# Attention with modulated norm: the start-up stage redistributed over GpSimd, ScalarE and TensorE

**Profile.** The page is one execution under the profiler, slowest core; times in us unless marked ns, Lnnn a source line. Parts: engine busy times, 40 slices in busy tenths (PEclk is TensorE's granted clock), DMA queues, the critical chain, the costliest instruction groups (busy, mean ns, idle before and its releaser), DMA issues.

```text
span 285.4 us, 5087 instructions; the slowest of 8 cores (284.1 to 285.4 us)
## 1 busy us (share of the span) xinstructions
PE 267.3 (94%) x1427; PEld 226.5 (79%) x1427; DVE 208.5 (73%) x384; ACT 178.0 (62%) x226; POOL 86.5 (30%) x113
## 2 busy tenths in 40 slices
PE   1497999989999999999999999999999999998986
PEld 1285789978878888888888888888888899996766
DVE  4587865686878668868888888889888544566871
ACT  2676665555665675576556766666666677754661
POOL 5268576760000000000000699999500000000210
PEclk9999999999999999999999999999999999999999
DMA  5950000000000000000039100000000000000000
GB/s 154 240 105 3 0 0 2 0 4 0 0 2 1 0 2 1 0 2 0 0 92 288 65 0 3 0 0 3 1 0 2 1 0 2 0 3 0 0 5 20
DMA packets 3875, 7.16 MB, mean 25 GB/s; under 512 B 620, under 2 KB 2440, under 8 KB 3464
## 3 DMA queue, kind: packets, MB, share of 16 engines
q1 hardware_dynamic: 3848, 6.84, 8.7%
HBM read 6.69 MB, written 0.13 MB: 24 GB/s over the span
## 4 chain that ended last, share of the span: by engine, by line
PE 87%; DMA 3%; DVE 3%; issue 3%; ACT 2%; SPq 1%; DVEq 0%; ACTq 0%
PE psum L1179 11%; PE psum L1314 10%; PE psum L1313 10%; PE psum L1315 10%; PE psum L1345 10%; PE psum L1346 10%; PE psum L1355 10%; DMA wk<-wk_dram 3%; PE psum L1108 3%; PE psum L1253 2%; PE psum L1096 2%; PE psum L1102 1%; DVE max_parts L842 1%; PE psum L1241 1%; PE psum L1430 1%
## 5 line engine op out<-in xcount | busy, mean ns | idle before, releaser
L842 DVE TENSOR_REDUCE max_parts<-psum 128x1 f32<-128x512 f32 x128 | 86.7, 689 | 33.9 <-PE psum L1179 31.1
L667 ACT ACTIVATE probs<-psum 128x1024 f32<-128x1024 f32 x63 | 64.8, 1028 | 63.9 <-PE psum L1315 62.6
L356 DVE TENSOR_TENSOR p_low<-probs,p_high 128x1024 fp32r<-128x1024 f32 x58 | 74.8, 1289 | 10.3 <-ACT p_high L672 9.5
L672 ACT CAST p_high<-probs 128x1024 fp32r<-128x1024 f32 x63 | 66.3, 1053 | 8.8
L1313 PE MATMUL psum<-q_high,zt_high 128*128 128x512 f32 (+1 forms) x160 | 59.8, 373 | 0.0
L1314 PE MATMUL psum<-q_low,zt_high 128*128 128x512 f32 (+1 forms) x160 | 55.7, 348 | 0.0
L1315 PE MATMUL psum<-q_high,zt_low 128*128 128x512 f32 (+1 forms) x160 | 55.6, 348 | 0.0
L1345 PE MATMUL psum<-p_high,zv_high 128*128 128x512 f32 (+1 forms) x160 | 53.4, 347 | 0.0
L1346 PE MATMUL psum<-p_high,zv_low 128*128 128x512 f32 (+1 forms) x160 | 53.4, 347 | 0.0
L1179 PE MATMUL psum<-zt_high,q_high 128*128 128x512 f32 x128 | 51.0, 401 | 1.7 <-DVE max_parts L842 1.3
L1355 PE MATMUL psum<-p_low,zv_high 128*128 128x512 f32 (+1 forms) x160 | 40.4, 350 | 0.0
(11 more groups left out here) (146 smaller groups left out, 287.6 us busy)
## 6 DMA issues: line engine op xcount, KB each, us to landing
w<-w_dram SPq DMA_DIRECT2D x3, 1024.0 KB, 10.7
x<-x_dram SPq DMA_DIRECT2D x4, 256.0 KB, 4.0
wv<-wv_dram SPq DMA_DIRECT2D x1, 512.0 KB, 11.0
wout_pairs<-wout_dram SPq DMA_DIRECT2D x2, 256.0 KB, 9.7
wmod<-wmod_dram SPq DMA_DIRECT2D x1, 256.0 KB, 8.8
wk<-wk_dram SPq DMA_DIRECT2D x1, 256.0 KB, 9.4
wq_t<-wq_t_dram SPq DMA_DIRECT2D x1, 256.0 KB, 10.1
wk<-wk_dram SPq DMA_DIRECT2D x1, 192.0 KB, 8.6
```

The costliest lines, as they stand in the source:

```text
L356: engine.tensor_tensor(p_low[:, s % SLOTS, :], probs[:, s % 2, :], p_high[:, s % SLOTS, :].bitcast(F32), ALU.subtract).then_inc(low_ok[by], 1)
L667: act.activation(probs[:, s % 2, :], psum[:, SCORE + 2 * (s % 2):SCORE + 2 * (s % 2) + 2, :] .rearrange("p a n -> p (a n)"), ACT.Exp, scal ...
L672: act.copy(p_high[:, s % SLOTS, :], probs[:, s % 2, :]).then_inc(high_ok, 1)
L842: dve.tensor_reduce(max_parts[:, g % 2, n:n + 1], aux_bank(work), AX_X, ALU.max).then_inc(aux_taken, 1)
```

**Old kernel.**

| | us |
|---|---|
| median of 3 runs | 287.02 (286.91 to 287.13) |
| profiled execution, its own time | 286.95 |
| its span, slowest core | 285.4 (cores 284.1 to 285.4) |
| PE busy in the span | 267.3 (94%) |
| DVE busy | 208.5 (73%) |
| ACT busy | 178.0 (62%) |
| POOL busy | 86.5 (30%) |

**Task.**

```python
mod = (silu(c) @ wmod).reshape(1, 6, 1, -1)            # sa, ca, ga, sb, cb, gb
ga, gb = (2 * (g >= 0) - 1) * maximum(abs(g), 0.25)    # for each of the two gates
h = layernorm(x) * (1 + ca) + sa                       # x: 1 x 2048 x 128
x = x + ga * attention(h, W_qkv, W_out)                # 16 heads of 64, softmax over 2048 keys
h = layernorm(x) * (1 + cb) + sb
x = x + gb * experts(h, Wg, W1, W2, W3)                # 8 experts, top 2, hidden 256
```

**Modification.** In the start-up stage: the SiLU of `c` is made from ScalarE's exponential and three VectorE steps, so that one activation table serves the stage; the Newton step and the shift of each chunk go to GpSimd, in six steps; of each four tiles GpSimd and ScalarE normalise two each (of the last four VectorE one); the low parts of the keys are no longer staged and subtracted, but `zv_low`, now made per chunk, is turned on TensorE and copied by ScalarE; the maxima units are placed between the later chunks; TensorE runs products whose results nothing reads (`keep_busy`) in its first two waits; the order of the products changes; eight instead of nine maxima units stand before step 0; the first score product of a half takes `q_low`, and the wait for the maxima stands behind it.

```diff
-START_UNITS = UNITS_H + 1
-UNITS_BY_STEP = [3] + [4] * 5 + [3] * 2 + [2] * (STEPS - 8)
+START_UNITS = UNITS_H
+UNITS_BY_STEP = [4] * 6 + [3] * 2 + [2] * (STEPS - 8)
-NORM_BY = [["dve", "pool", "pool", "pool"]] * (KEY_CHUNKS - 1) + [["dve", "dve", "pool", "pool"]]
+NORM_BY = [["pool", "pool", "act", "act"]] * (KEY_CHUNKS - 1) + [["dve", "pool", "act", "act"]]
-START_AUX = (AUX, AUX + 1, START_FILLS["q0"])
+START_AUX = (AUX, AUX + 1)
+IDLE_BANK, IDLE_WORK = START_FILLS["z3"], (11, 5)
 # sync: wq_pairs(0) is issued ahead of rows_in(1)
 # GpSimd
+            def chunk_root(n):
+                tiles = slice(4 * n, 4 * n + 4)
+                r, w, v, minus = (a[:, tiles] for a in (rstd, newton, half_var, shift))
+                pool.wait_ge(half_ok, n + 1)
+                pool.wait_ge(root_ok, n + 1)
+                pool.tensor_tensor(w, r, r, ALU.mult).then_inc(chunk_steps, 1)
+                pool.tensor_scalar(minus, mv[:, tiles, 0], -1.0, None, ALU.mult).then_inc(chunk_steps, 1)
+                pool.wait_ge(chunk_steps, CHUNK_OPS * n + 1)
+                pool.tensor_tensor(w, w, v, ALU.mult).then_inc(chunk_steps, 1)
...
+            def values_low(n):
+                tiles = slice(4 * n, 4 * n + 4)
+                pool.wait_ge(zv_high_ok, n + 1)
+                pool.tensor_tensor(zv_low[:, tiles, :], z_aug[:, tiles, :], zv_high[:, tiles, :].bitcast(F32), ALU.subtract
+                                   ).then_inc(zv_low_ok, 1)
+            chunk_root(0)
+            normalise(0)
+            chunk_root(1)
+            normalise(1)
+            values_low(0)
+            chunk_root(2)
+            normalise(2)
+            chunk_root(3)
+            normalise(3)
+            for n in range(1, KEY_CHUNKS):
+                values_low(n)
 # ScalarE
-            act.activation(silu_c[:, 1:2], silu_c[:, 0:1], ACT.Silu).then_inc(silu_c_ok, 1)
+            act.activation(silu_c[:, 1:2], silu_c[:, 0:1], ACT.Exp, scale=-1.0).then_inc(exp_c_ok, 1)
+            def normalise(n):
+                act.wait_ge(chunk_steps, CHUNK_OPS * (n + 1))
+                for t in [t for t in norm_tiles["act"] if t // 4 == n]:
+                    act.activation(z_aug[:, t, 1:P], x[:, t, 1:P], ACT.Identity, bias=shift[:, t:t + 1], scale=rstd[:, t:t + 1]
+                                   ).then_inc(normed["act"], 1)
+            def turned_lows(n):
+                act.copy(zt_low[:, BANK * n:BANK * (n + 1)], filled_by(f"low{n}")).then_inc(act_took, 1)
...
+                if s == 0:
+                    turned_lows(2)
+                    turned_lows(3)
 # VectorE
             for u in range(START_UNITS):
+                if u == 2:
+                    dve.wait_ge(chunk_steps, CHUNK_OPS * KEY_CHUNKS - 1)
+                    for t in norm_tiles["dve"]:
+                        normalise(z_aug, t, x, slice(1, P)).then_inc(normed["dve"], 1)
                 maximum(u)
 # TensorE
+            def keep_busy(times):
+                for _ in range(times):
+                    pe.matmul(psum[:, IDLE_BANK, 0:P], ident[:, :], ones[:, :], start=True, stop=True)
+            def turn_lows(n):
+                bank = fill(f"low{n}")
+                pe.wait_ge(zv_low_ok, n + 1)
+                for t in range(4 * n, 4 * n + 4):
+                    ins = pe.transpose(bank[:, P * (t % 4):P * (t % 4 + 1)], zv_low[:, t, :].bitcast(F32), ident[:, :])
+                ins.then_inc(filled, 1)
...
+            maximum(0)
+            maximum(1)
+            turn_tokens(2)
+            maximum(2)
+            maximum(3)
+            bank = fill("bk0")
+            pe.wait_ge(wk_in[1], 16)
+            scaled_weights(bank, range(1, 4), wk, cmat_k).then_inc(filled, 1)
+            maximum(4)
+            turn_tokens(3)
...
+            maximum(5)
+            turn_lows(0)
+            maximum(6)
+            maximum(7)
+            start_queries(1)
+            turn_lows(1)
+            turn_maxima(0)
             later_modulation()
...
-                    pe.matmul(bank, zt_high[:, keys], step_queries(q_high, s), start=True, stop=False)
-                    pe.matmul(bank, zt_high[:, keys], step_queries(q_low, s), start=False, stop=False)
+                    pe.matmul(bank, zt_high[:, keys], step_queries(q_low, s), start=True, stop=False)
+                    if g == 0 and n == 0 and t % (STEPS_G // 2) == 0:
+                        pe.wait_ge(neg_ok, t // (STEPS_G // 2) + 1)
+                    pe.matmul(bank, zt_high[:, keys], step_queries(q_high, s), start=False, stop=False)
...
+                if s == 0:
+                    for k in (2, 3):
+                        turn_lows(k)
```

More of the change, by code:

```diff
@@ L55 @@
 NEVER = -3.0e38
-CHUNK_ROOT_STEPS, ROOT_STEPS = 4, 3
+CHUNK_OPS, ROOT_STEPS = 6, 3
 LAG = 2
@@ L183, in build_program @@
         silu_c_ok, c_wide_ok = sem("silu_c_ok"), sem("c_wide_ok")
-        stats_ok, mv_ok, log_ok, root_ok, root_steps = (
-            sem(n) for n in ("stats_ok", "mv_ok", "log_ok", "root_ok", "root_steps"))
+        stats_ok, mv_ok, log_ok, root_ok, half_ok, chunk_steps, root_steps = (
+            sem(n) for n in ("stats_ok", "mv_ok", "log_ok", "root_ok", "half_ok", "chunk_steps", "root_steps"))
+        exp_c_ok, silu_steps = sem("exp_c_ok"), sem("silu_steps")
         shift_ok = sem("shift_ok")
         norm_own = sem("norm_own")
-        normed = {by: sem(f"norm_{by}") for by in ("dve", "pool")}
+        normed = {by: sem(f"norm_{by}") for by in ("dve", "pool", "act")}
         y_ok = sem("y_ok")
@@ L392, in _ @@
             wk_pairs(0)
+            wq_pairs(0)
             rows_in(1)
-            wq_pairs(0)
             rows_in(2)
@@ L442, in _ @@
             pool.memset(wout_pairs[:, :, :], 0.0).then_inc(consts, 1)
[L445 to L454, removed]
@@ L457, in _ @@
-            pool.wait_ge(zv_high_ok, 1)
-            pool.tensor_tensor(zv_low[:, :, :], z_aug[:, :, :], zv_high[:, :, :].bitcast(F32), ALU.subtract
-                               ).then_inc(zv_low_ok, 1)
+            def chunk_root(n):
[7 more added lines that the diff above has]
+                pool.tensor_tensor(w, w, v, ALU.mult).then_inc(chunk_steps, 1)
+                pool.wait_ge(chunk_steps, CHUNK_OPS * n + 3)
+                pool.tensor_scalar(w, w, 1.5, None, ALU.add).then_inc(chunk_steps, 1)
+                pool.wait_ge(chunk_steps, CHUNK_OPS * n + 4)
+                pool.tensor_tensor(r, r, w, ALU.mult).then_inc(chunk_steps, 1)
+                pool.wait_ge(chunk_steps, CHUNK_OPS * n + 5)
+                pool.tensor_tensor(minus, minus, r, ALU.mult).then_inc(chunk_steps, 1)
@@ new lines, in normalise @@
+            def normalise(n):
+                pool.wait_ge(chunk_steps, CHUNK_OPS * (n + 1))
+                for t in [t for t in norm_tiles["pool"] if t // 4 == n]:
+                    pool.tensor_scalar(z_aug[:, t, 1:P], x[:, t, 1:P], rstd[:, t:t + 1], shift[:, t:t + 1], ALU.mult, ALU.add
+                                       ).then_inc(normed["pool"], 1)
+            def values_low(n):
[3 more added lines that the diff above has]
+                                   ).then_inc(zv_low_ok, 1)
@@ L487, in _ @@
             pool.wait_ge(wout_in, 32)
-            pool.wait_ge(zv_low_ok, 1)
+            pool.wait_ge(zv_low_ok, KEY_CHUNKS)
             for h in range(2):
@@ L554, in start_queries, with modulation @@
                 act.copy(q_high[:, BANK * g:BANK * (g + 1)], filled_by(f"q{g}")).then_inc(act_took, 1)
[L557 to L565, removed]
+            def modulation():
+                bank = filled_by("mods")
+                act.copy(mods[:, 0:1], bank[:, 0:1])
+                act.add(mods[:, 1:2], bank[:, 1:2], 1.0).then_inc(mods_ok, 1)
+                act.wait_ge(mods_ok, 1)
+                act.wait_ge(consts, 5)
+                act.activation(cmat_k[:, :], spread[:, :], ACT.Copy, scale=mods[:, 1:2]).then_inc(act_took, 1)
+                act.wait_ge(act_took, 1)
+                act.copy(cmat_v[:, 1:P], cmat_k[:, 1:P])
+                act.copy(cmat_v[:, 0:1], mods[:, 0:1]).then_inc(cmat_ok, 1)
             def inverse_root(n, tiles):
@@ L575, in chunk_root, with normalise, turned_tokens @@
                 inverse_root(n + 1, slice(4 * n, 4 * n + 4))
-            act.preload_act_table_set("natural_log_exp_and_others")
+            def normalise(n):
+                act.wait_ge(chunk_steps, CHUNK_OPS * (n + 1))
+                for t in [t for t in norm_tiles["act"] if t // 4 == n]:
+                    act.activation(z_aug[:, t, 1:P], x[:, t, 1:P], ACT.Identity, bias=shift[:, t:t + 1], scale=rstd[:, t:t + 1]
+                                   ).then_inc(normed["act"], 1)
+            def turned_tokens(n):
+                act.copy(zt_high[:, BANK * n:BANK * (n + 1)], filled_by(f"z{n}")).then_inc(act_took, 1)
@@ new lines, in turned_lows, with values_high, later_modulation @@
+            def turned_lows(n):
+                act.copy(zt_low[:, BANK * n:BANK * (n + 1)], filled_by(f"low{n}")).then_inc(act_took, 1)
```

(142 more changed lines are left out.)

27 lines of the change are left out of this document (6 added, 21 removed).

**Forecast.** No single engine was taken as full in the first 28 us; later TensorE mostly is, so its early gains set the end. Minus 2.5, plus 1.9, minus 1.0, a moved maximum 0.2: about 1.5 us less, 285.4 us, range 283.6 to 287.3.

**After the run.** New time over old: 1.0351, so slower.

The change makes the kernel slower: 296.83 us (296.74 to 298.6) against 287.07 us (286.91 to 287.67) on the same chip, ratio 1.0351 over all these runs, 95% interval 1.0309 to 1.0392. In a few executions of any of these kernels, the kernel before among them, one die runs slower at a lower granted clock (287.02 us became 320.29 us); these slow runs are left out of every time given here. The profiled execution took 296.9 us; its slowest core spans 295.4 us, 10.0 us more than before.

A forecast was written before the change was run, and what follows sets the result against it.

The forecast's parts named there:

- That GpSimd starts near 7.3 us and is done with the last roots near 19 us: Start-up: GpSimd as new gate, per 512 tokens six steps of 0.3 us, two tiles at 0.55 us, plus one split.
- That the first maxima begin earlier: Start-up: table load and wait for the second key weights leave the path to the first maxima; six further maxima give 23 us.
- That turning the maxima leads to the first scores in about 1.7 us: End of start-up: after maxima ending at 23 us, turning them puts first scores near 24.7 instead of 27.21 us: minus 2.5 us.
- That the early products run at the full clock and stay there: Early TensorE products: at the later pace about 2.6 us of work would be saved, most of it hidden behind other waits.
- That step 1 starts 4.4 us after step 0, and that about 1 us comes back: Steps 0 and 1: turned low parts and ScalarE copies cost up to 1.9 us; VectorE's lead with maxima returns about 1 us.
- The moved maximum, priced at 0.2 us: Maxima: the one maximum moved by the change was claimed to add 0.2 us.
- The strongest way to the other side: Start-up: fourth chunk held some 3 us longer, first scores at 27.5 us, low parts paid in full: 288.3 us; slower 0.17.

**Why the prediction was wrong.**

The forecast was 285.4 us, about 1.5 us faster; measured were 296.83 against 287.07 us, 9.8 us slower. The main cause is the order of the lists: in the changed kernel the roots of the 512-token chunks wait in the in-order lists of ScalarE and GpSimd behind work on the chunk before. Between the first maximum product and the turning of the maxima 5.87 of the 10.0 us of longer span are lost on the slowest core. With those two lists reordered and TensorE's gaps filled the kernel took 293.16 us, 3.7 us less, and of these the filling alone, which held the clock, gave 0.7 us (296.13 us). The other losses are the second modulation (1.7 to 1.8 us) and what comes after the first scores (2 us).

**That GpSimd starts near 7.3 us and is done with the last roots near 19 us: this step failed.** The terms were sized well: six small steps took 1.65 us per chunk (1.8 us forecast), two tiles 0.91 us (1.1 us), a split 1.26 us. But they were added up as if GpSimd never waited. It began at 7.17 us, then stood still for 5.99 us: ScalarE had the Ln of chunk 1 in its list behind the first weights, the own tokens, the first turned chunk and the first queries, and issued it at 15.24 us, although the statistics were there at 11.1 us. ScalarE's next Ln stood behind its half of normalising chunk 1, which waits for GpSimd, and so on around. The last root was done at 25.05 us. This order stands in the kernel; the forecast read the durations of one engine and not the alternation of two. With the lists reordered the last root was done at 18.6 us, where the forecast had put it. The Trainium skill, "TensorE: Matmul & The Clock Gate", section "Architectural detail: the array is 16× 32×32, not 1× 128×128", says of the engines' queues that "ACT/DVE are strict FIFO", ACT being ScalarE. The trace agrees: an Ln with its input ready stood 4.1 us behind the items ahead of it.

**That the first maxima begin earlier.** The first queries and the first turned chunk were there by 15.05 us, but in TensorE's list the turning of chunk 1 stands ahead of the first maximum, and it waited until 18.95 us. So the first maximum came at 19.68 us, as before (19.73 us), and the maxima took 11.96 us instead of 6.09 us.

**That turning the maxima leads to the first scores in about 1.7 us.** It took 3.46 us. The forecast did not follow the second modulation, now behind the maxima: its bank must first be emptied by VectorE's low part of the first queries, then ScalarE copies it, and only then the next weight product and the first scores run. Moving it ahead gave 1.8 us alone (295.01 us) and 1.7 us on top of the reordered lists (291.45 us).

**That the early products run at the full clock and stay there.** The idle products did raise the pace: turning chunk 0 took 0.63 us at 12.41 us, where it took 1.06 us at 16.67 us before. But the 4.58 us in which TensorE then waited for chunk 1 brought the granted clock to 0.50, and it stayed there until 28.5 us, in a stretch where the kernel before was at the full pace. Keeping it up by idle products of the right length gave back only 0.7 us, since the chunks were late all the same. Nor did the idle products help every core. On the two cores that ended last the second group of five ran at half the pace, 2.48 us instead of 1.36 us; on the slowest it held the first weight product until 10.11 us, though its input was ready at 8.84 us. With all idle products left out the kernel took 298.20 us, 1.4 us more, yet its first scores came no later on the slowest core (34.74 against 35.10 us): there the clock fell again at the first scores; the four cores where it did so took 296.1 to 296.9 us, the four others 294.9 to 295.4 us. The Trainium skill, same page, section "HAM oscillation — how this bites in real kernels", describes waits of TensorE, there for transfers, after which it starts again at half clock. The trace agrees, here after a wait for GpSimd and ScalarE, with 0.50 in 20 to 28 us.

**That step 1 starts 4.4 us after step 0, and that about 1 us comes back.** The first half held: 4.24 us. The second did not: at step 4 the changed kernel was 1.9 us behind the kernel before, counted from the first scores of core 0. Nor did it come back later: from the first scores to the end the cores at the full clock in step 0 took 260.2 to 260.7 us instead of 258.2 to 258.4 us. With the low parts of two chunks left out of step 0, 1.0 of the 1.9 us went; in the time of that kernel (296.99 us) this did not show, because the clock of its slowest core fell in step 0. The other 0.9 us stays. The moved maximum, priced at 0.2 us, its time on TensorE, fits it: VectorE needs 0.69 us for each, had idled 3.19 us before the first of step 0, and TensorE waits 0.48 us for a bank. No run isolates it.

**The strongest way to the other side** was named: GpSimd's steps or ScalarE's fuller list hold the fourth chunk some 3 us. The place was right, the size was not. It was held 5.6 us (turned at 26.57 against 20.96 us), and the modulation and the clock came on top.

What stays open: with the reordered lists, the filled gaps and the earlier modulation in one kernel 4.4 us remain (291.45 against 287.02 us). The 1.9 us of step 0 are untouched. The first scores of the slowest core start 2.45 us later than before (29.66 against 27.21 us), and part of this is the clock again: on this core alone it fell, to 0.50 in 14 to 16 us, so 12 idle products took 4.11 us instead of 2.84 us, and chunk 1, whose tiles were ready at 17.71 us, was turned at 18.70 us. The seven other cores start their scores at 27.08 to 28.38 us (25.81 to 27.21 us before) and end at 287.4 to 288.5 us (284.1 to 285.4 us before). Which share of the rest is the order on TensorE, the two banks for maxima instead of three, or ScalarE's normalising was not separated. The split of the 3.7 us between ScalarE's order and GpSimd's order is not clean either: ScalarE's alone gave 0.8 us (296.06 us), with first scores 2.9 us earlier, but step 0 of its slowest core at a clock of 0.55 to 0.60, which cost that core about 1.5 us. Cores differ too: in one execution the first scores of the changed kernel came between 32.52 us (core 0) and 35.10 us (core 7, the slowest).

**What to carry to other kernels.**

Before moving a step of a chain to another engine, write the lists of both engines side by side and put a time to every item ahead of the step; the duration of the step is the smaller part. A stage that goes back and forth between two in-order engines for each chunk needs the short step that releases the other engine at the head of each list. Price a moved unit on the engine that is slowest for it, and work that only fills an engine's wait by what stands behind the next wait. Such filling has to end before the wait does at the lower clock too: the same five products took 1.36 us on one core and 2.48 us on another. Read more than the slowest core: the time from a landmark to the end, core by core, separated here what the time of the kernel mixed.

**What the runs showed of the hardware.**

- After a wait of 4.58 us TensorE's granted clock was 0.50 from 20 to 28.5 us, through 4 us of continuous work at the end. With ScalarE's roots early, TensorE was 70% busy in 28 to 32 us, with no single wait over 0.73 us, and then the clock fell to 0.55, in the middle of dense products; in the changed kernel a stretch just as busy (2.80 of 4 us, 32 to 36 us on core 7) was followed by 1.00.
- Where the clock fell in the first 4 us of the scores (means of 0.57 to 0.72), a core took about 1 to 2 us more from its first scores to its end. This happened on some cores of the changed kernel and of four of its eight variants.
- The profile page of the kernel before shows a clock of 1.00 from the start, although its products before 18 us took about twice as long as later (1.62 us for six, against 0.89 us for eight). With all idle products left out two cores show 1.00 throughout, though turning chunk 1 took 1.09 us on them as on the cores at 0.50. The record seems to begin with the first change; the duration of a known product is the better sign.
- Six dependent GpSimd steps on 128x4 elements took 1.65 us, 0.19 to 0.23 us each and 0.34 to 0.38 us from one dependent step to the next.
- One fp32 product of 128 columns stands in the trace as two records and took 0.227 us at the full clock (40 in 9.09 us).
